# Attention heads on one core: two low-part subtractions change engines, and the next head's row maxima are spread differently over the steps

**Profiler page.** The page is one execution under the profiler, slowest core; times in us unless marked ns, Lnnn a source line. Parts: engine busy times, 40 slices in busy tenths (PEclk is TensorE's granted clock), DMA queues, the critical chain, the costliest instruction groups (busy, mean ns, idle before and its releaser), DMA issues.

```text
span 1719.9 us, 30467 instructions
## 1 busy us (share of the span) xinstructions
PE 1660.3 (97%) x9262; PEld 1369.7 (80%) x9262; DVE 1161.7 (68%) x2377; ACT 1104.9 (64%) x1684; POOL 906.1 (53%) x764
## 2 busy tenths in 40 slices
PE   7999999999999999999986999999999999999996
PEld 7987677767767776776665999999999999999992
DVE  6437777777777777778697676665665566556544
ACT  3222788787878887887686566666665565556544
POOL 2321888878788888882764433434334343343422
PEclk9999999999999999999997999999999999999998
DMA  7676211111111111112664897897987887788776
GB/s 241 188 220 196 62 50 50 49 49 49 49 49 49 49 49 49 49 49 74 232 229 128 287 269 225 245 274 208 281 237 201 224 265 217 208 249 239 192 190 217
DMA packets 103715, 276.87 MB, mean 161 GB/s; under 512 B 19833, under 2 KB 37625, under 8 KB 93625
## 3 DMA queue, kind: packets, MB, share of 16 engines
q1 hardware_dynamic: 78169, 213.29, 38.0%
q0 software_dynamic: 25440, 62.27, 17.4%
HBM read 194.75 MB, written 63.72 MB: 150 GB/s over the span
## 4 chain that ended last, share of the span: by engine, by line
PE 87%; DVE 6%; issue 2%; DMA 2%; ACT 2%; POOL 1%; SPq 0%; DVEq 0%; ACTq 0%; POOLq 0%
PE p_prj L91 26%; PE a_op L883 11%; PE a_mp L842 8%; PE a_sp L901 7%; PE p_at_ps L91 7%; PE p_logit_ps L91 7%; PE e_qp L91 5%; PE a_op L874 5%; PE p_ht_ps L2057 3%; PE e_vp L91 2%; PE p_at_ps L2080 2%; DVE part_max L759 2%; PE a_sp L905 1%; PE a_shared L860 1%; PE a_mp L845 1%
## 5 line engine op out<-in xcount | busy, mean ns | idle before, releaser
L709 POOL TENSOR_TENSOR prob_lo<-prob,prob_hi 128x1024 fp32r<-128x1024 f32 x211 | 451.5, 2157 | 141.6 <-DVE prob_hi L788 132.6
L759 DVE TENSOR_REDUCE part_max<-a_mp 128x1 f32<-128x512 f32 (+2 forms) x600 | 359.5, 610 | 70.5 <-PE a_mp L842 40.4
L1446 POOL DMA_INDIRECT acc_rows<-m_y_out,m_row_ids x108 | 176.1, 1631 | 410.7 <-ACT m_y_out L1615 385.9
L744 ACT ACTIVATE prob<-a_sp 128x1024 f32<-128x1024 f32 x320 | 293.6, 930 | 64.4 <-PE a_sp L905 34.9
L91 PE MATMUL p_prj<-m_w_hi,m_ht_hi 128*128 128x352 f32 x888 | 297.5, 335 | 1.8 <-DVE m_ht_lo L1855 1.4
L91 PE MATMUL p_prj<-m_w_lo,m_ht_hi 128*128 128x352 f32 x888 | 288.0, 324 | 0.0
L91 PE MATMUL p_prj<-m_w_hi,m_ht_lo 128*128 128x352 f32 x888 | 287.0, 323 | 0.0
L1879 DVE TENSOR_TENSOR m_w_lo<-m_w_raw,m_w_hi 128x704 fp32r<-128x704 f32 (+1 forms) x357 | 270.7, 797 | 22.8 <-ACT m_w_hi L1621 22.4
L1621 ACT ACTIVATE m_w_hi<-m_w_raw 128x704 fp32r<-128x704 f32 (+1 forms) x357 | 229.0, 713 | 17.5 <-PE p_prj L91 16.8
L1865 DVE TENSOR_TENSOR m_at_lo<-p_at_ps,m_at_hi 128x384 fp32r<-128x384 f32 x111 | 61.8, 557 | 252.0 <-ACT m_at_hi L1607 252.0
L731 ACT ACTIVATE prob_hi<-prob 128x1024 fp32r<-128x1024 f32 x216 | 203.2, 941 | 6.8
(11 more groups left out here) (314 smaller groups left out, 3336.0 us busy)
## 6 DMA issues: line engine op xcount, KB each, us to landing
m_w_raw<-wexp SPq DMA_DIRECT2D x51, 1408.0 KB
m_w_raw<-wexp SPq DMA_DIRECT2D x51, 768.0 KB
qk_parts<-rows SPq DMA_DIRECT2D x64, 256.0 KB, 3.2
multi<-qk_parts SPq DMA_DIRECT2D x42, 256.0 KB, 5.0
acc_rows<-p_zeros SPq DMA_DIRECT2D x2, 4352.0 KB, 18.8
v_head<-v_all SPq DMA_DIRECT2D x16, 520.0 KB, 3.0
k_stack<-qk_parts SPq DMA_DIRECT2D x21, 256.0 KB, 4.1
q_stack<-qk_parts SPq DMA_DIRECT2D x21, 256.0 KB, 6.2
```

What stands on the lines that cost most here:

```text
L709: nc.gpsimd.tensor_tensor(prob_lo[:, t % RING, :, c0:NB], prob[:, t % RING, :, c0:NB], f32(prob_hi[:, t % RING, :, c0:NB]), ALU.subtract). ...
L744: nc.scalar.activation(prob[:, t % RING, :, c0:NB], sp_[:, t % 2, :, c0:NB], ACT.Exp, scale=SCALE).then_inc(prob_ready, 1)
L759: nc.vector.reduce_max(part_max[:, qb, kb:kb + 1], mp[:, n % 2, 0:width], AX_X).then_inc(piece_done, 1)
L1446: nc.gpsimd.indirect_dma_start(acc_dram[sum_of(t)], bass.IndirectOffsetOnAxis(ap=row_id(t), axis=0), y_out[:, t % 4, :], None, compute_op= ...
```

**Old kernel.**

| | before |
|---|---|
| median of 3 runs | 1719.4 us (1718.43 to 1723.72) |
| profiled execution, its own time | 1721.68 us |
| span of the profile | 1719.9 us |
| PE busy | 1660.3 us (97%) |
| DVE busy | 1161.7 us (68%) |
| ACT busy | 1104.9 us (64%) |
| POOL busy | 906.1 us (53%) |

**Reference program.**

```python
qkv = x @ W_qkv.T                                   # x: 2048 x 512, normalised
q, k, v = jnp.split(qkv, 3, axis=-1)                # 16 heads of 32
attn = jnp.einsum('bhqd,bhkd->bhqk', q, k) * SCALE
attn = jnp.where(causal[None, None], attn, -jnp.inf)
probs = jax.nn.softmax(attn, axis=-1)
out = jnp.einsum('bhqk,bhkd->bhqd', probs, v)
...
x = x + _layernorm(attention(_layernorm(x)))
x = x + _layernorm(experts(_layernorm(x)))
```

**Change tried.** Two tables change. Over steps 5 to 19 the pieces for the next head's maxima go from 3, 4, 3, 4, 2, 1, 2, 1, 3, 3, 3, 3, 3, 3, 2 to 3, 3, 3, 3, 3, 2, 3, 2, 3, 3, 3, 3, 2, 2, 2; both add up to 40. In all heads but the last, the low part of tile 10 goes from VectorE to POOL and that of tile 2 from POOL to VectorE. The reduction of the first 12 row blocks' partial maxima (`row_maxima`, part "a") moves with the table from the start of step 15 to that of step 14.

```diff
-PIECES_AT = (0, 0, 0, 0, 0, 3, 4, 3, 4, 2, 1, 2, 1, 3, 3, 3, 3, 3, 3, 2)
+PIECES_AT = (0, 0, 0, 0, 0, 3, 3, 3, 3, 3, 2, 3, 2, 3, 3, 3, 3, 2, 2, 2)
 PIECES_AT_FIRST = (1, 1, 1, 2, 2, 3, 3, 3, 3, 2, 1, 2, 1, 2, 2, 2, 2, 2, 3, 2)
...
 WHOLE = {7, 17, 18}
 HI_DVE, HI_DVE_LAST = {2, 3, 9}, {1, 2, 3, 4, 5, 8, 9, 11, 13, 15, 19}
-LO_POOL, LO_POOL_LAST = set(range(NS)) - {0, 1, 10} - WHOLE, {0}
+LO_POOL, LO_POOL_LAST = set(range(NS)) - {0, 1, 2} - WHOLE, {0}
```

**Forecast.** TensorE was taken to bound the kernel where the change acts. Gross gain 28 us, less 8 us for new waits and 2 us for POOL, gave 18 us net: 1701 us, range 1688 to 1717 us.

**Effect.** Faster: a run takes 0.54% less time than it did.

| | before | after |
|---|---|---|
| median | 1720.55 us (5 runs, 1718.43 to 1723.72) | 1712.4 us (5 runs, 1710.7 to 1713.03) |
| ratio after / before | | 0.9946, 95% interval 0.9934 to 0.9957 |
| span of the profile | 1719.9 us | 1710.6 us |
| PE / DVE / ACT / POOL busy | 1660.3 / 1161.7 / 1104.9 / 906.1 us | 1655.9 / 1157.1 / 1104.7 / 889.2 us |

The change makes the kernel 0.54% faster. The gain is 8.15 us, under half of the forecast 18 us; the measured median lies inside the forecast range.

A forecast was written before the change was run, and what follows sets the result against it.

The forecast's parts named there:

- The price of a wait: Fourth pieces of steps 6 and 8: each wait for VectorE's reduction is worth 0.74 + 0.26 = 1.0 us.
- the gross gain: Steps 6 and 8 lose their fourth pieces in 14 of the 16 heads: 14 x 2 x 1.0 = 28 us.
- 8 us for new waits: Steps 9 and 15: three reductions fill VectorE's step, plus an output block read-out; 0.6 us a head, 8 us deducted.
- 2 us for POOL: POOL's low part of tile 16: slack of 2.66 us nearly used up as TensorE comes earlier; 2 us deducted.
- the swap of the low parts as a cost: Tiles 2 and 10: POOL's total stays, but its tiles 10 to 16 become one run; one more low part costs 2.39 us.

**Why the direction was right and the size was not.**

The forecast was 1701 us, 18 us less than before; the kernel went from 1720.55 to 1712.4 us, ratio 0.9946 (0.9934 to 0.9957). The main cause of the gain is that steps 6 and 8 no longer hold a fourth piece (a score product for the next head's row maxima) that waits for VectorE. With one of them put back in step 6, a head took 40.74 us instead of 40.34 us. So that wait is worth 0.40 us a head; the wait at step 8, read from the length of that step in the two traces and not run by itself, is worth 0.45 us. Of the gain, 6.9 us lie in the 14 heads that use the table: 14 x 0.49 us, from a head of 40.83 us to one of 40.34 us. Two removed waits less the 0.32 us that came back at step 9 make 0.40 + 0.45 - 0.32 = 0.53 us, beside 0.49 us over all 14 heads and 0.56 us over the last 13 (in the first of the 14 TensorE once waits for POOL). The remaining 1.25 us of the 8.15 us between the medians are not settled.

**The price of a wait: the step that failed.** The forecast priced each of the two waits at 1.0 us: 0.74 us for VectorE's reduction, which stands in the chain of waits ahead of the fourth piece, and 0.26 us more in the piece itself. Measured at step 6, a wait is worth 0.40 us. The forecast took a link of the chain for idle time of the engine that bounds the kernel. The link says which event released the fourth piece; it starts when an earlier piece ends, and TensorE has other products queued between the two. While VectorE reduced for 0.70 us, TensorE still streamed a product with the values and a narrow third piece, and stood still only behind these, for about 0.30 us; of the 0.26 us in the piece, 0.1 us was lost. So the gross gain was 14 x 0.85 = 12 us and not 28 us. These 16 us are more than the whole miss of 10 us. Both deductions were too large as well, 8 us for new waits where 4.5 us came back and 2 us for POOL where it cost 0.4 us, and made up for part of it. By the measured prices the sum is 12 - 4.5 - 0.4 = 7 us, as the 14 heads show. That the measured time lies inside the forecast range of 1688 to 1717 us owes something to errors that offset each other.

**The waits given back.** The forecast had 0.6 us a head in steps 9 and 15, because three reductions take VectorE about as long as a step takes TensorE, and it must read out an output block there. There is one new wait, at step 9: with that step's third piece moved to step 12, a head took 40.02 us instead of 40.34 us, and the kernel 1709.01 us. So 0.32 us a head came back. The reason given was only half right. In program order the read-out of step 9 stands behind that step's three reductions, so it can't delay them. VectorE is late because it has run without a pause since step 8: the trace has seven reductions in one run of 4.32 us. And TensorE is early, because the products with the values in step 9 are narrow ones (0.35 us for a pair, where a wide pair takes 0.62 us). These two readings of why VectorE comes last are from the trace; no run separates them. At step 15 nothing was added; steps 14 and 15 together took 4.30 us before and 4.22 us after.

**POOL.** The forecast set 2 us aside for POOL coming late with the low part of tile 16, which TensorE takes at the start of the next head. It came late once, at the end of the first head: TensorE waited for it, and the step took 1.90 us instead of 1.51 us, 0.39 us in all. In the middle heads it was in time, with 1.55 us of slack left; with the low parts swapped and the old table of pieces kept, the kernel took 1721.71 us against 1721.8 us. POOL regained time there because the change also ended a collision. Before, POOL's low part of tile 9, VectorE's of tile 10 and a multiplication on POOL ran into each other. These are the timelines of POOL and VectorE before, and then POOL's after, in the same place of the head (start us, us, engine, line, operation):

```profile
513.39 2.37 POOL L709 TENSOR_TENSOR prob_lo<-prob,prob_hi 128x1024 fp32r<-128x1024 f32 x1 [1.66 <-DVE prob_hi L788]
515.29 1.56 DVE L795 TENSOR_TENSOR prob_lo<-prob,prob_hi 128x1024 fp32r<-128x1024 f32 x1
515.73 1.38 POOL L700 TENSOR_TENSOR rows<-o_sum,recip 128x128 f32 x1
517.07 10.85 POOL L709 TENSOR_TENSOR prob_lo<-prob,prob_hi 128x512 fp32r<-128x512 f32 x5
```

```profile
509.41 0.39 POOL L700 TENSOR_TENSOR rows<-o_sum,recip 128x128 f32 x1
509.77 13.09 POOL L709 TENSOR_TENSOR prob_lo<-prob,prob_hi 128x1024 fp32r<-128x1024 f32 x6
```

VectorE's subtraction began 0.47 us before POOL's ended and took 1.56 us, where it takes 1.23 us with POOL idle. The multiplication began inside VectorE's subtraction and ended 0.26 us after it; it took 1.38 us, and 0.39 us in the changed kernel, where no VectorE subtraction runs beside it. POOL's run behind it is longer by one low part (13.09 us against 10.85 us), but starts 0.36 us after the start of the multiplication instead of 1.34 us. The Trainium skill, page "SBUF — State Buffer", section "SBUF: two separate sides", says that of a VectorE operation with two SBUF inputs and a GpSimd operation that reads SBUF, whichever starts first keeps the other out for the whole instruction. The trace agrees: of the three operations, each of the two later ones starts inside the one before it and takes longer than alone, 1.56 us against 1.23 us on VectorE and 1.38 us against 0.39 us on POOL.

**What the forecast did not see: the two halves need each other.** The forecast's sum took the new table of pieces as the gain and the swap of the low parts as a cost. With the table changed and the low parts left as they were, the kernel became slower (1727.34 us against 1721.8 us, ratio 1.0031, 1.0021 to 1.0041), and the swap alone changed nothing (ratio 0.9999, 0.9988 to 1.001). The swap only pays with the new table, and there it is worth 0.90 us a head (41.24 us without it, 40.34 us with it). In the old table the light steps 10 to 12 had left room on VectorE for the low part of tile 10, which takes it 1.6 to 1.8 us. With three pieces in step 11 and two in step 12 that room is gone, and TensorE waits in step 13.

**What to carry to other kernels.**

A link of another engine in the chain of waits is not idle time of the busy engine: here one of 0.70 us was worth 0.40 us. Before pricing it, read the busy engine's own timeline over the link and count only the stretch in which it starts nothing. Where work is moved among steps, look at each receiving step: here over a third of what two steps gained (0.32 of 0.85 us) came back in the one that was short on the busy engine's side. An uneven table may be uneven because it fits around another operation, and then table and operation have to move together.

**What the runs showed of the hardware.**

The same subtraction of 128 by 1024 values took POOL 2.39 us and VectorE 1.23 us while POOL was idle. Where VectorE's began before a POOL subtraction had ended, it took longer by somewhat less than the overlap: 1.56 us with 0.47 us of overlap in the kernel before, and 1.83 us with 0.76 us in the kernel with the new table of pieces alone, where POOL's ran from 517.63 to 518.92 us. A POOL multiplication of 0.39 us that began inside VectorE's subtraction became one of 1.38 us. What it costs to move work between these two engines thus depended on what ran beside it as well as on the engine.
